# Depthwise 5x5 convolution on TensorE: products in 64x64 tiles, four blocks of each channel swapped between PSUM halves, one image in four stored from ScalarE's queue

### Which function is being tuned?

```python
# x: (16, 256, 128, 128) float32; weight: (256, 1, 3, 3)
def _gn(v, G=32, eps=1e-5):            # statistics over 8 channels x 128 x 128 of one image
    B_, C_, H_, W_ = v.shape
    g = v.reshape(B_, G, C_ // G, H_, W_)
    m = jnp.mean(g, axis=(2, 3, 4), keepdims=True)
    s = jnp.var(g, axis=(2, 3, 4), keepdims=True)
    return ((g - m) / jnp.sqrt(s + eps)).reshape(v.shape)

kernel = _build_rpdc_kernel(weight)    # 5x5 per channel: 8 taps at POS_IDX, the same 8 negated at NEG_IDX
conv = jax.lax.conv_general_dilated(_gn(x), kernel, (1, 1), [(2, 2), (2, 2)],
                                    dimension_numbers=('NCHW', 'OIHW', 'NCHW'), feature_group_count=256)
out = x + conv
```

### Which lines change?

Each channel's products are now 64 rows by 64 columns, and the two of eight that meet no band are not computed: a row half feeds both output halves through the middle band, and only the neighbouring half through the other. Blocks 0 to 14 (`wide`, 480 columns) go to their own half of PSUM, blocks 15 to 18 (`crossed`, 128 columns) to the opposite half. VectorE takes two channels at a time: one transpose for the wide blocks, two for the crossed ones. The sums over partitions take four small products in two steps and come after channel 1. The stores of the fourth image of a quad leave SyncE and are issued by ScalarE, one behind each normalising pass of the quad after the next.

```diff
-EVENT = 2
-AHEAD = 2
-SETS = 3
+EVENT = 1
+AHEAD = 3
+CROSSED = 4
+WIDES = 4
+CROSSINGS = 2
...
+    WIDE = NBLK - CROSSED
...
-        z = sb("z", [P, ZR, 2 * SPLIT, BLK])
+        z = sb("z", [P, ZR, NBLK, BLK])
         unused = sb("unused", [P, CG, W])
-        bands = sb("bands", [P, CG, 3 * QR, BLK])
+        bands = sb("bands", [P, CG, DIAGS, BLK])
...
-        conv = ctx.enter_context(nc.psum_tensor("conv", [P, SETS, 2, 512], F32))
+        wide = ctx.enter_context(nc.psum_tensor("wide", [P, WIDES, 512], F32))
+        crossed = ctx.enter_context(nc.psum_tensor("crossed", [P, CROSSINGS, 512], F32))
...
                 if t + SLOTS < T:
-                    sp.wait_ge(stored[b], (t + 1) * 16 * QR)
+                    if b < QB - 1:
+                        sp.wait_ge(stored[b], (t + 1) * 16 * QR)
+                    else:
+                        sp.wait_ge(last_stored[t % SLOTS], (t // SLOTS + 1) * 16 * QR)
                     load(t + SLOTS, b)
...
                 store(t, 2)
                 reload(t, 0)
-                store(t, 3)
                 reload(t, 1)
                 reload(t, 2)
                 reload(t, 3)
...
+            halves = (lower, upper)
+            def weights(c, rows, shift, half):
+                e = QR * (1 - shift) - HALO + 2 * half
+                return bands[rows, c, e:e + 2, :]
+            def moving(j, c, rows, shift):
                 pair = patches[:, (j * PAIRS + c // 2) % RING].rearrange("p (c n) i -> p c n i", c=2)
+                return pair[rows, c % 2, :, 1 + shift:1 + shift + BLK]
+            def to_wide(j, c, rows, shift, half, start=False, stop=False):
                 return nc.tensor.matmul(
-                    conv[:, (j * CG + c) % SETS, half, 0:n * BLK], bands[rows, c, e:e + QR, :],
-                    pair[rows, c % 2, first:first + n, 1 + shift:1 + shift + BLK],
-                    start=start, stop=stop)
-            def lead(j, c, half):
-                product(j, c, half, lower, 0, True, False)
-            def lead_halo(j, c, half):
-                product(j, c, half, lower, 1, False, False).then_inc(lower_made, 1)
-            def follow(n, j, c, half):
-                pe.wait_ge(lower_made, n * 2 + half + 1)
-                product(j, c, half, upper, 0, False, False)
-            def follow_halo(j, c, half):
-                mm = product(j, c, half, upper, -1, False, True)
-                if half == 1:
-                    mm.then_inc(conv_made, 1)
-            def total(what):
-                nc.tensor.matmul(totals[:, what, :], ones[:, :], sums[:, what, :], start=True, stop=True)\
-                    .then_inc(totals_made, 1)
-            def statistics(t):
-                pe.wait_ge(square_made, (t + 2) * QB)
-                if isinstance(t, int) and t == T - 2:
-                    total(slice(0, 1))
-                else:
-                    pe.wait_ge(sum_made, (t + 3) * QB)
-                    total(slice(0, 2))
+                    wide[halves[half], (j * CG + c) % WIDES, 0:WIDE * BLK], weights(c, rows, shift, half),
+                    moving(j, c, rows, shift)[:, 0:WIDE], start=start, stop=stop)
+            def to_crossed(j, c, rows, shift, half, start=False, stop=False):
+                at = c % 2 * CROSSED * BLK
+                return nc.tensor.matmul(
+                    crossed[halves[1 - half], (j * PAIRS + c // 2) % CROSSINGS, at:at + CROSSED * BLK],
+                    weights(c, rows, shift, half), moving(j, c, rows, shift)[:, WIDE:NBLK],
+                    start=start and c % 2 == 0, stop=stop and c % 2 == 1, skip_group_check=True)
+            def channel(n, j, c, between=None):
+                lead = n < T * CG if isinstance(n, int) else True
+                late = 1 <= n <= T * CG if isinstance(n, int) else True
+                later = 2 <= n if isinstance(n, int) else True
+                one, two = ((j, c - d) if c >= d else (j - 1, c - d + CG) for d in (1, 2))
+                if lead:
+                    to_wide(j, c, lower, 0, 1, start=True)
+                if late:
+                    pe.wait_ge(lower_wide, n)
+                    pe.nop(nofuse=True)
+                    to_wide(*one, upper, 0, 0)
+                if lead:
+                    to_wide(j, c, lower, 0, 0, start=True)
+                if late:
+                    to_wide(*one, upper, 0, 1, stop=True)
+                if lead:
+                    to_wide(j, c, lower, 1, 1).then_inc(lower_wide, 1)
+                if late:
+                    to_wide(*one, upper, -1, 0, stop=True).then_inc(wide_made, 1)
+                if between is not None:
+                    between(lower)
+                if lead:
+                    if c % 2 == 0 and not (isinstance(n, int) and n < 4):
+                        pe.wait_ge(z_made, n - 2)
+                        pe.nop(nofuse=True)
+                    to_crossed(j, c, lower, 0, 1, start=True)
+                if later:
+                    pe.wait_ge(lower_crossed, n - c % 2)
+                    pe.nop(nofuse=True)
+                    to_crossed(*two, upper, 0, 0)
+                if lead:
+                    to_crossed(j, c, lower, 1, 1)
+                if later:
+                    to_crossed(*two, upper, -1, 0, stop=True)
+                if lead:
+                    to_crossed(j, c, lower, 0, 0, start=True).then_inc(lower_crossed, 1)
+                if later:
+                    to_crossed(*two, upper, 0, 1, stop=True).then_inc(crossed_made, 1)
+                if between is not None:
+                    between(upper)
...
+            def total(rows, what, n):
+                if rows == upper:
+                    pe.wait_ge(total_begun, n)
+                    pe.nop(nofuse=True)
+                for half in range(2):
+                    mm = nc.tensor.matmul(totals[halves[half], what, :], ones[rows, 0:HP], sums[rows, what, :],
+                                          start=rows == lower, stop=rows == upper)
+                mm.then_inc(total_begun if rows == lower else totals_made, 1)
...
+                def statistics(rows):
+                    if rows == lower:
+                        pe.wait_ge(square_made, (t + 2) * QB)
+                        if what.stop == 2:
+                            pe.wait_ge(sum_made, (t + 3) * QB)
+                            pe.nop(nofuse=True)
+                    total(rows, what, t + 3)
                 for c in range(CG):
-                    n = t * CG + c
-                    follows = not (first and c == 0)
-                    behind = (j if c else j - 1, (c - 1) % CG)
+                    pairs = t * PAIRS + c // 2
                     if first:
                         pe.wait_ge(band_made, c + 1)
+                        pe.nop(nofuse=True)
                     elif j % QUADS == 0 or not isinstance(t, int):
                         pe.wait_ge(added, (t - 1) * CG + c + 2)
                     if c % 2 == 0:
-                        pe.wait_ge(patches_made, t * PAIRS + c // 2 + 1)
-                    if not (first and c < SETS):
-                        pe.wait_ge(z_made, n - SETS + 1)
-                    for half in range(2):
-                        lead(j, c, half)
-                        if follows:
-                            follow(n - 1, *behind, half)
-                        lead_halo(j, c, half)
-                        if follows:
-                            follow_halo(*behind, half)
-                    if c == EVENT and not last:
-                        statistics(t)
+                        pe.wait_ge(patches_made, pairs + 1)
+                        if not (first and c // 2 < 2):
+                            pe.wait_ge(wide_kept, pairs - 1)
+                    pe.nop(nofuse=True)
+                    channel(t * CG + c, j, c, statistics if c == EVENT and not last else None)
...
+            def store_last(t, j, q):
+                if q == 0:
+                    act.wait_ge(added, (t + 1) * CG)
+                g = (t - j) // QUADS + j // QUADS
+                act.dma_start(out_q[g, j % QUADS, QB - 1, QUADRANTS[q]],
+                              image(j, QB - 1)[QUADRANTS[q] * BLK:(QUADRANTS[q] + 1) * BLK])\
+                    .then_inc(last_stored[j % SLOTS], 16)
...
                     for b in range(QB):
                         normalize(t + 1, j + 1, b)
+                        if not isinstance(t, int) or t >= 1:
+                            store_last(t - 1, j - 1, b)
...
             def add(t, j, c):
-                pool.wait_ge(z_made, t * CG + c + 1)
+                pool.wait_ge(z_made, (t * PAIRS + c // 2) * 2 + 2)
                 result = xt[:, j % SLOTS, c, :].rearrange("p (n w) -> p n w", w=OUTW)
-                nc.gpsimd.tensor_tensor(result, result, z[:, c % ZR, 0:NBLK, 0:OUTW], ALU.add).then_inc(added, 1)
+                nc.gpsimd.tensor_tensor(result, result, z[:, c % ZR, :, 0:OUTW], ALU.add).then_inc(added, 1)
...
-            def from_patches(t, j, c):
```

(91 more changed lines are left out.)

### Where does the old version spend its time?

The page is one execution under the profiler, slowest core; times in us unless marked ns, Lnnn a source line. Parts: engine busy times, 40 slices in busy tenths (PEclk is TensorE's granted clock), DMA queues, the critical chain, the costliest instruction groups (busy, mean ns, idle before and its releaser), DMA issues.

```text
span 2243.2 us, 54574 instructions
## 1 busy us (share of the span) xinstructions
PE 2205.4 (98%) x16722; PEld 1620.2 (72%) x16722; DVE 1599.0 (71%) x2212; ACT 1872.3 (83%) x3074; POOL 1514.9 (68%) x1285
## 2 busy tenths in 40 slices
PE   6999999999999999999999999999999999999997
PEld 4677777777777777777777777777777777777775
DVE  2677777777777777777777777777777777777775
ACT  3888888888888888888888888888888888888882
POOL 1477766777766777766777766777766777767775
PEclk9999999999999999999999999999999999999999
DMA  9599999999999999999999999999999999999985
GB/s 169 129 237 251 256 251 252 249 249 247 251 247 251 248 246 250 250 248 248 250 247 248 249 250 248 248 250 248 248 250 248 246 252 249 248 248 249 248 213 136
DMA packets 1114426, 538.52 MB, mean 240 GB/s; under 512 B 65696, under 2 KB 1114280, under 8 KB 1114280
## 3 DMA queue, kind: packets, MB, share of 16 engines
q1 hardware_dynamic: 1114288, 537.32, 94.4%
HBM read 268.62 MB, written 268.44 MB: 239 GB/s over the span
## 4 chain that ended last, share of the span: by engine, by line
PE 98%; ACT 1%; DMA 0%; DVE 0%; issue 0%; POOLq 0%; POOL 0%; SPq 0%; ACTq 0%; DVEq 0%
PE conv L193 95%; PE totals L217 2%; PE conv L258 2%; ACT unused L297 0%; DMA mask<-band_mask_dram 0%; ACT unused L283 0%; ACT u L315 0%; DVE patches L407 0%; POOLq L64 0%; POOL xt L365 0%; DVE z L415 0%; SPq L165 0%; SPq L166 0%; ACT minus_mean L288 0%; ACT root L308 0%
## 5 line engine op out<-in xcount | busy, mean ns | idle before, releaser
L193 PE MATMUL conv<-patches,bands 64*128 64x320 f32 (+1 forms) x16384 | 2138.3, 417 | 8.1 <-DVE patches L407 8.1
L193 PEld LDWEIGHTS conv<-patches,bands 64*128 64x128 f32 x16384 | 1555.1, 186 | 535.8 <-issue 9.4
L365 POOL TENSOR_TENSOR xt<-xt,z 128x532 f32<-128x532 f32 x1024 | 1349.4, 1318 | 678.8 <-DVE z L415 664.2
L415 DVE STREAM_TRANSPOSE z<-conv 128x640 f32<-128x640 f32 x1024 | 848.9, 829 | 564.9 <-PE conv L193 563.8
L407 DVE STREAM_TRANSPOSE patches<-u 128x1216 f32<-128x1216 f32 x512 | 718.3, 1403 | 6.2 <-ACT u L315 6.2
L297 ACT ACTIVATE unused<-xt,minus_mean 128x1024 f32<-128x1024 f32 x512 | 588.7, 1150 | 22.0
L315 ACT ACTIVATE u<-xt,shift,scale 128x1024 f32<-128x1024 f32 x512 | 593.9, 1232 | 1.1 <-DVE shift L396 1.1
L283 ACT ACTIVATE unused<-xt 128x1024 f32<-128x1024 f32 x512 | 543.5, 1062 | 28.4 <-DMA xt<-x_dram 10.2
L305 ACT ACTIVATE stat<-totals,eps 128x4 f32<-128x4 f32 x128 | 30.5, 238 | 258.8 <-PE totals L217 252.5
L360 POOL TENSOR_TENSOR bands<-mask,periods 128x240 f32<-128x240 f32 x256 | 173.6, 679 | 38.3 <-DVE periods L449 38.3
L297 ACT ACTIVATION_READ_ACCUMULATOR unused<-xt,minus_mean 128x1 f32 x512 | 95.6, 187 | 0.0
(11 more groups left out here) (18 smaller groups left out, 69.5 us busy)
## 6 DMA issues: line engine op xcount, KB each, us to landing
xt<-x_dram SPq DMA_DIRECT2D x2048, 128.0 KB, 3.2
out_dram<-xt SPq DMA_DIRECT2D x2048, 128.0 KB, 2.7
xt<-tap_select_dram SPq DMA_DIRECT2D x1, 160.0 KB
xt<-taps_dram SPq DMA_DIRECT2D x1, 8.0 KB
mask<-band_mask_dram SPq DMA_DIRECT2D x1, 15.0 KB
```

Source lines behind the costliest of these rows:

```text
L193: return nc.tensor.matmul(conv[:, (j * CG + c) % SETS, half, 0:n * BLK], bands[rows, c, e:e + QR, :], pair[rows, c % 2, first:first + n, 1 ...
L365: nc.gpsimd.tensor_tensor(result, result, z[:, c % ZR, 0:NBLK, 0:OUTW], ALU.add).then_inc(added, 1)
L415: nc.vector.transpose(z[:, c % ZR], conv[:, (j * CG + c) % SETS, :, 0:SPLIT * BLK])\
```

### What were the times without the change?

| | |
|---|---|
| median of three runs | 2244.88 us |
| profiled execution | 2244.97 us, span 2243.2 us |
| TensorE (PE) busy | 2205.4 us, 98% |
| weight loads (PEld) busy | 1620.2 us, 72% |
| ScalarE (ACT) busy | 1872.3 us, 83% |
| VectorE (DVE) busy | 1599.0 us, 71% |
| GpSimd (POOL) busy | 1514.9 us, 68% |
| packets of the one data queue | 537.32 MB, 94.4% of 16 DMA engines' span |
| granted TensorE clock | 0.998 |

### What happened to the run time?

Run time went up by 2.6%.

The changed kernel takes 2303.32 us (median of four runs, 2302.81 to 2303.84), against 2244.52 us before (median of four runs): 1.0262 times as long, 95% interval 1.0244 to 1.028. It is 59 us slower. The profiled execution's span is 2301.0 us. The granted TensorE clock is 0.997, the upper of its two levels, as before (0.998).

The account below looks back on a forecast made before the run. The prediction took TensorE to bound the kernel, with ScalarE's ring (16.1 us) and DMA (16.5 us) close behind; about 16.25 us a quad instead of 17.0 over 128 quads gave 2150 us, between 2070 and 2240.

Parts of the forecast that it names:

- the one on ScalarE's ring: ScalarE's chain in a quad: 14.94 us of own work plus the way through the sums, about 16.1 us a quad.
- about 1.2 us through the sums: ScalarE's wait for the sums on TensorE, now two steps instead of one: estimated 1.2 us at the least.
- the four stores hidden behind passes: Four store issues a quad, 0.50 us each, moved from SyncE to ScalarE: expected hidden behind passes of 1.16 us.
- The prediction's way to a slower kernel: ScalarE's four issues unhidden, beside a wait for the last additions: 18.1 us a quad or more, some 2390 us; slower 0.20.
- The time of a channel on TensorE: Fullest of four side-by-side tiles has 2176 columns: 1.87 us a channel, against 2.088; alone 225 us saved, near 2020 us.
- a quad of 16.25 us: Whole quad after the change: about 16.25 us instead of 17.0, giving back some 95 us over 128 quads.
- The DMA bound: Same packets at a full share: 16.5 us a quad, if a second queue does not move them faster.

### Why the prediction of a faster kernel was wrong

**The main cause.** The first of the stores moved to ScalarE waits for the last additions of its quad on GpSimd, and the second normalising pass stands behind that wait in ScalarE's stream. That is 0.96 us in three quads of four and about 1.6 us in the fourth, inside the ring (ScalarE's passes, the sums on TensorE, ScalarE again) that had become the slowest. With the same four stores issued one pass later the kernel took 2201.02 us instead of 2303.32, and with them back on SyncE 2205.26; the kernel before took 2244.03 in those comparisons. So the tiles and the new order save about 39 us, and the wait costs about 100.

**Why the additions came late.** Three parts of the change, read from the code and the traces and not tried one by one, moved the end of the additions and the sums towards each other. The sums moved up from behind channel 2 to channel 1. The crossed products of a channel end two channels later, so those of a quad's last pair end right beside the sums. And GpSimd gets two channels together, after VectorE's second crossed transpose, 2.6 us of additions that cannot begin earlier. In the kernel before, the last addition of a quad is this one on GpSimd:

```profile
1014.59 1.31 POOL L365 TENSOR_TENSOR xt<-xt,z 128x532 f32<-128x532 f32 x1
```

It ends at 1015.90, about 2.1 us ahead of the first instruction behind the sums, which starts at 1018.02. After the change the additions end 3.6 us behind that instruction. With the stores moved alone in the kernel before, there was nothing to wait for, and the time stayed at 2244.73 us.

**The step that failed** was the one on ScalarE's ring: 14.94 us of its own work and about 1.2 us through the sums, 16.1 us a quad, with the four stores hidden behind passes. In the changed kernel the ring took about 17.2 us in three quads of four and 17.8 us in the fourth. The work and the way through the sums were right: a quad of the changed kernel has 1.05 us for the sums, and single quads of the kernel with later stores ran in 16.01 us. The issues were hidden as well. What the sum left out was what an issue waits for: a price was set on issuing, and none on the wait that comes with it, which measured 0.96 to 1.6 us. The prediction's way to a slower kernel named that wait, but gave it no term of its own beside 2.0 us of unhidden issues, at 2390 us. The wait alone was enough.

**What held.** The time of a channel on TensorE was put at 1.87 us, that of the fullest of the four tiles that work side by side. TensorE's timeline of the changed kernel shows a pair of channels that waits for nothing, from one pair's crossed products to the next pair's:

```profile
1016.28 0.64 PE L220 MATMUL crossed<-patches,bands 64*64 64x128 f32 x11 [0.42 <-DVE z L495]
...
1020.00 0.29 PE L220 MATMUL crossed<-patches,bands 64*64 64x128 f32 x1
```

3.72 us for two channels is 1.86 each, against 2.088 before. The Trainium skill, "TensorEngine Tiling (Array Packing)", section Key Properties, states that different tiles can execute weight loads and products in parallel; the trace agrees with this for four tiles, with that 1.86 us. But other pairs of the same quad took 4.2 to 4.7 us, as they waited for ScalarE's sums or for VectorE, which had itself waited for the late normalising passes. So a gain on the engine that was last is worth only the distance to the next ring.

**The size without the wait.** 2150 us was forecast for a quad of 16.25 us, and the two kernels with the wait taken out ran at 16.54 us (later stores) and 16.60 us (stores back on SyncE), 2201 and 2205 us. The forecast also took 17.0 us, the length of the stretch that it read, for a quad of the kernel before; the average there is 16.91 us, a difference of 12 us over 128 quads. Of the 1.08 us that the wait lasted in a quad on average, 0.82 came back with the later stores. There ScalarE waits 1.41 us for the sums on average, not 1.05, and TensorE is busy for 1885 of the 1900 us between 200 and 2100 us (1815 in the changed kernel), so it comes to the sums later. With the later stores, a pair that waits for nothing takes 3.66 us on TensorE (1017.53 to 1021.19) and the pair behind it 4.21. Which wait makes up this remainder was not tried and stays open.

**The DMA bound.** A full share of one queue was put at 16.5 us a quad, and the forecast of 16.25 us lay between that and ScalarE's 16.1. No run tried this bound by itself. With the later stores, on two queues, ScalarE waited for no load between 200 and 2100 us, so the loads were not what held its 16.54 us. With the stores back on SyncE the share was 1.00 in that time, and ScalarE waited 32.9 us for loads, 0.29 us a quad: there the one queue, or SyncE's 32 issues a quad, had a part in the 16.60 us. Which of the two stays open. The Trainium skill, "DMA: Bandwidth & Descriptors", section Issuing engines are not separate DMA queues, states that issuing from several engines saves only the sequencer's time for issuing. No run here tests it: the stores moved alone left the time where it was, 2244.73 us against 2244.03, but TensorE set the time there.

### What carries over to other kernels?

Before a transfer is put into the stream of an engine that computes, ask what its semaphore waits for, and when that comes in the new order; the work behind it in the stream waits as well. Price the wait apart from the issue: here the issues cost nothing that a run shows, and one wait in each quad cost about 100 us in all, which moving the issues by one pass gave back. When the bounding engine gets faster, follow the next ring all the way round with the new times of its events, not only with its busy time.

### What did the runs show of the hardware?

A weight load of 64x64 took 132 ns, one of 64x128 took 186 ns, so half the columns cost well over half the time. A 128 KB issue in ScalarE's stream lasted 0.32 to 1.13 us in the changed kernel, and with such issues among them the passes of 1.2 us followed each other every 1.14 us, as without. The share of the DMA engines went above 1 when a second queue was open: with only the stores moved in the kernel before it was 1.06 at 249 GB/s, against 0.97 at the same 249 GB/s (both between 200 and 2100 us). So it is not a measure of the room left once two queues are in use.
